# Feed-forward pipeline of a cross-attention layer: inverse roots as powers on GpSimd, affine part folded into weights, residual formed at output, six gather buffers, a new order

## The edit

- The hand-made inverse square root of VectorE (`inverse_root`, eleven small dependent operations, and more in front of it for A) is replaced by one power operation of GpSimd (`root`), between `spreads` (statistics) and `scales` (offsets) on VectorE. Other work may stand between the two.
- The gains g1 and g2 are multiplied into the up weights as these are split (`weight_high` on ScalarE, `weight_low` on VectorE, where GpSimd split the low parts before), and the offsets be1 and be2 go through the weights into the SiLU's bias (`column_bias`, 32 small matmuls). `turned` then has one ScalarE operation for each half where it had two.
- The residual of A is no longer made by ScalarE (`residual_rows`): its scale is applied as the block's output is added, its offset in `gated`, together with `dcw`.
- The gathers have six buffers, two of them in rows of `ya` that are not yet in use.
- The order of the blocks, `BLOCKS`, is the same, but each is now worked as a whole, where parts of A and B blocks alternated. The turns, statistics, combines and gathers are placed anew.

```diff
-TURNS = (("A", 0), ("A", 1), ("B", 0), ("A", 2), ("B", 1), ("L", 0), ("A", 3), ("B", 2), ("L", 1), ("B", 3), ("L", 2), ("L", 3))
+TURNS = (("A", 0), ("A", 1), ("B", 0), ("A", 2), ("B", 1), ("A", 3), ("L", 0), ("B", 2), ("B", 3), ("L", 1), ("L", 2), ("L", 3))
+YG = 6
...
+        def slot_rows(n):
+            i = n % YG
+            return yg[:, i, :, :] if i < 4 else ya[:, 4 * i - 8:4 * i - 4, :]
...
+            sp.wait_ge(bias_moved, 1)
...
-            def inverse_root(w):
...
-            def scales(kind, src, g):
...
+            def spreads(kind, g):
                 r = slice(4 * g, 4 * g + 4)
-                j = "ABL".index(kind)
-                statistics(src, g)
+                if kind == "A":
+                    dve.wait_ge(combined, 4 * g + 4)
+                statistics(ya if kind == "B" else x, g)
                 for n in range(4 * g, 4 * g + 4):
                     last = dve.bn_aggr(mv[:, n, :], st[:, n, :])
                 link(last)
-                link(dve.tensor_scalar(v8[:, 0:4], mv[:, r, 1], EPS, None, ALU.add))
+                last = dve.tensor_scalar(vA[:, 0, r], mv[:, r, 1], EPS, None, ALU.add)
                 if kind == "A":
-                    link(dve.reciprocal(u8[:, 0:4], v8[:, 0:4]))
...
-                    dve.tensor_tensor(ofN[:, j, r], ofA[:, r], y8[:, 4:8], ALU.mult).then_inc(scaled[kind], 1)
+                    last = dve.tensor_scalar(vA[:, 1, r], mv[:, r, 1], 1.0 + EPS, EPS * EPS, ALU.mult, ALU.add)
+                last.then_inc(spread[kind], 1)
+                dve.wait_ge(spread[kind], g + 1)
+            def scales(kind, g):
+                r = slice(4 * g, 4 * g + 4)
+                dve.wait_ge(rooted[kind], g + 1)
+                if kind == "A":
+                    dve.scalar_tensor_tensor(ofs[:, 0:2, r], mv[:, r, 0].unsqueeze(1).to_broadcast([P, 2, 4]), -1.0, scl[:, 0:2, r],
+                                             ALU.mult, ALU.mult).then_inc(scaled[kind], 1)
                 else:
-                    inverse_root(4)
-                    dve.tensor_copy(scN[:, j, r], y8[:, 0:4])
-                    dve.scalar_tensor_tensor(ofN[:, j, r], mv[:, r, 0], -1.0, y8[:, 0:4], ALU.mult, ALU.mult).then_inc(scaled[kind], 1)
+                    j = 1 + "ABL".index(kind)
+                    dve.scalar_tensor_tensor(ofs[:, j, r], mv[:, r, 0], -1.0, scl[:, j, r], ALU.mult, ALU.mult).then_inc(scaled[kind], 1)
                 dve.wait_ge(scaled[kind], g + 1)
...
-                    src = ps[:, 2 + c, :] if kind == "L" else tF[:, c, :]
-                    dve.tensor_tensor(xTL[:, c, g * 512:(g + 1) * 512], src, f32(xTH[:, c, g * 512:(g + 1) * 512]),
+                    dve.tensor_tensor(xTL[:, c, g * 512:(g + 1) * 512], ps[:, 2 + c, :], f32(xTH[:, c, g * 512:(g + 1) * 512]),
                                       ALU.subtract).then_inc(xT_low, 1)
...
-                dst = ya if kind == "A" else x
                 dve.wait_ge(down_done, FIRST + 4 * pos + 4)
-                if kind == "A":
-                    dve.wait_ge(rows_made, 4 * g + 4)
-                else:
+                if kind == "B":
                     dve.wait_ge(residual_added, g + 1)
                 for t in range(4):
+                    n = 4 * g + t
                     acc = ps[:, 4 + 2 * (pos % 2) + t // 2, (t % 2) * D:(t % 2 + 1) * D]
-                    dve.tensor_tensor(dst[:, 4 * g + t, :], acc, dst[:, 4 * g + t, :], ALU.add).then_inc(evac_done, 1)
+                    if kind == "A":
+                        dve.scalar_tensor_tensor(ya[:, n, :], x[:, n, :], scl[:, 0, n:n + 1], acc, ALU.mult, ALU.add).then_inc(evac_done, 1)
+                    else:
+                        dve.tensor_tensor(x[:, n, :], acc, x[:, n, :], ALU.add).then_inc(evac_done, 1)
                 dve.wait_ge(evac_done, 4 * (M_FA + pos + 1))
-                if kind == "A":
...
-                    scales("L", x, g)
+            def gated(g):
+                for n in range(4 * g, 4 * g + 4):
+                    dve.scalar_tensor_tensor(ya[:, n, :], ya[:, n, :], ofs[:, 0, n:n + 1], dcw[:, n, :], ALU.add, ALU.mult).then_inc(block_added, 1)
+                dve.wait_ge(block_added, 4 * g + 4)
+            def weight_low(kind, i):
+                raw, high, low, gain = {"A": (rawA[:, i, :, :], blocks(wH, 1 - i, True), blocks(wL, 1 - i, True), 0),
+                                        "B": (blocks(wS, 1 - i, True), fH[:, i, :, :], (fL0, fL1)[i], 4)}[kind]
+                dve.wait_ge(w_high, 1 + 2 * "AB".index(kind) + i + 1)
+                for k in range(2):
+                    c = slice(k * D, (k + 1) * D)
+                    dve.scalar_tensor_tensor(low[:, 0, c], raw[:, 0, c], cols[:, gain + k:gain + k + 1], f32(high[:, 0, c]), ALU.mult, ALU.subtract)
+                dve.tensor_tensor(low[:, 1, :], raw[:, 1, :], f32(high[:, 1, :]), ALU.subtract).then_inc(w_low, 1)
...
+            weight_low("A", 0)
+            weight_low("A", 1)
+            combine(0)
+            combine(1)
+            weight_low("B", 0)
+            weight_low("B", 1)
+            dve.wait_ge(bias_moved, 1)
+            dve.tensor_tensor(cb[:, :], ps[:, 1, 0:8], cols[:, 8:16], ALU.add).then_inc(columns_ready, 1)
+            combine(2)
+            combine(3)
+            spreads("A", 0)
+            scales("A", 0)
...
+            ffn_low("A", 0, 0)
+            combine(6)
+            ffn_low("A", 0, 1)
+            combine(7)
+            ffn_low("A", 0, 2)
+            spreads("A", 1)
+            ffn_low("A", 0, 3)
+            scales("A", 1)
+            block_out("A", 0)
+            turned_low("A", 1)
+            gated(0)
+            spreads("B", 0)
+            ffn_low("A", 1, 0)
+            scales("B", 0)
+            ffn_low("A", 1, 1)
+            combine(8)
+            ffn_low("A", 1, 2)
+            ffn_low("A", 1, 3)
+            turned_low("B", 0)
+            combine(9)
...
-            def residual_rows(g):
...
-                    act.activation(ya[:, n, :], x[:, n, :], ACT.Identity, scale=scA[:, n:n + 1], bias=ofA[:, n:n + 1]).then_inc(rows_made, 1)
+                    act.activation(dst[:, t, :], src[:, n, :], ACT.Identity, scale=scl[:, j, n:n + 1],
+                                   bias=ofs[:, j, n:n + 1]).then_inc(normed[kind], 1)
             def turned(kind, g):
                 i = TURNS.index((kind, g))
-                older = [q for q in range(i) if TURNS[q][0] != "L"]
                 for c in range(2):
                     act.wait_ge(xT_done, 8 + 2 * i + c + 1)
-                    high = xTH[:, c, g * 512:(g + 1) * 512]
...
-                        act.activation(high, ps[:, 2 + c, :], ACT.Identity, scale=scale, bias=bias).then_inc(xT_copied, 1)
+                    act.activation(xTH[:, c, g * 512:(g + 1) * 512], ps[:, 2 + c, :], ACT.Identity).then_inc(xT_copied, 1)
             def ffn_silu(kind, g, c):
                 n = FIRST + 4 * BLOCKS.index((kind, g)) + c
-                col = (8 if kind == "A" else 12) + c
+                col = (0 if kind == "A" else 4) + c
                 act.wait_ge(up_done, n + 1)
                 wait_low(act, n - 1)
-                act.activation(hF[:, n % 2, :], ps[:, n % 2, :], ACT.Silu, bias=cols[:, col:col + 1])
+                act.activation(hF[:, n % 2, :], ps[:, n % 2, :], ACT.Silu, bias=cb[:, col:col + 1])
                 act.wait_ge(down_done, n - 1)
-                act.activation(hH[:, n % 2, :], ps[:, n % 2, :], ACT.Silu, bias=cols[:, col:col + 1]).then_inc(silu_done, 1)
+                act.activation(hH[:, n % 2, :], ps[:, n % 2, :], ACT.Silu, bias=cb[:, col:col + 1]).then_inc(silu_done, 1)
+            def weight_high(kind, i):
+                raw, high, gain = {"A": (rawA[:, i, :, :], blocks(wH, 1 - i, True), 0),
+                                   "B": (blocks(wS, 1 - i, True), fH[:, i, :, :], 4)}[kind]
+                for k in range(2):
+                    c = slice(k * D, (k + 1) * D)
+                    act.activation(high[:, 0, c], raw[:, 0, c], ACT.Identity, scale=cols[:, gain + k:gain + k + 1])
+                act.activation(high[:, 1, :], raw[:, 1, :], ACT.Copy).then_inc(w_high, 1)
...
-            for i in range(2):
-                pool.wait_ge(w_high, 2 + i)
-                pool.tensor_tensor(blocks(wL, 1 - i, True), rawA[:, i, :, :], f32(blocks(wH, 1 - i, True)), ALU.subtract).then_inc(w_low, 1)
             pool.wait_ge(slots_done, TOPK + 1)
             for i in range(4):
                 pool.wait_ge(tile_stored[i], PAIRS // 4 * 16)
             def gather(n):
-                wait(pool, combined, n - 3)
+                wait(pool, combined, n - YG + 1)
                 for k in range(TOPK):
-                    pool.indirect_dma_start(yg[:, n % 4, k, :], None, ys_d, bass.IndirectOffsetOnAxis(ap=idG[:, n, k:k + 1], axis=0),
-                                            bounds_check=TILES * P - 1, oob_is_err=False).then_inc(gathered[n % 4], 16)
```

(248 more changed lines are left out.)

134 lines of the change are left out of this document (11 added, 123 removed).

## The computation

```python
def _layernorm(x, g, b):
    m = jnp.mean(x, axis=-1, keepdims=True)
    v = jnp.mean(jnp.square(x - m), axis=-1, keepdims=True)
    return (x - m) * jax.lax.rsqrt(v + EPS) * g + b

def _ffn(x, g, be, W1, b1, W2, b2):
    y = _layernorm(x, g, be)
    y = jax.nn.silu(y @ W1 + b1)
    y = y @ W2 + b2
    return y + x
...
xr = _ffn(x, g1, be1, W1a, b1a, W1b, b1b)
y = xr * dcwhz
y = _ffn(y, g2, be2, W2a, b2a, W2b, b2b)
return y
...
x = x + _L1_xattn_ref(ctx_1024, _layernorm(x, axis=-1), ...)
x = x + _L1_ffn_ref(_layernorm(x, axis=-1), ...)
```

## Where the time went without the edit

| | before |
|---|---|
| median of three runs (lowest, highest) | 1977.99 us (1974.35, 1978.93) |
| the profiled execution: its time, its span | 1975.1 us, 1973.3 us |
| busy over the span: PE, DVE, ACT, POOL | 85%, 64%, 26%, 24% |
| first gather issued, first row added to x | 645.0 us, 651.9 us |
| last block's matmuls end, last layer's first matmuls | 875.97 us, 887.5 us |

### Profiler output for the unedited kernel

One profiled execution on the slowest core, in us unless ns is written; L12 is line 12 of the kernel. 1 busy time (PEld: TensorE's weight loads), 2 busy tenths in 40 slices (PEclk: granted clock), 3 DMA queues, 4 the chain that ended last, 5 costly groups with the idle time before them and its releaser, 6 DMA issues.

```text
span 1973.3 us, 28728 instructions
## 1 busy us (share of the span) xinstructions
PE 1669.9 (85%) x9522; PEld 1434.5 (73%) x9522; DVE 1257.0 (64%) x2540; ACT 504.8 (26%) x848; POOL 473.7 (24%) x363
## 2 busy tenths in 40 slices
PE   4798534867888257759999999999999999999998
PEld 4796423425887146647888888888888888888887
DVE  4353479784566477545767676766666666767675
ACT  2444011212333245542211121212121212121121
POOL 1233324773780761000101010101010100101010
PEclk9898756987999577779999999999999999999999
DMA  9100001323775330000000000000000000000001
GB/s 367 39 1 11 17 0 40 131 70 98 241 235 156 100 96 22 1 16 17 32 16 32 16 32 16 31 17 18 30 16 32 16 32 16 32 16 32 16 0 43
DMA packets 53807, 106.00 MB, mean 54 GB/s; under 512 B 6512, under 2 KB 37808, under 8 KB 53744
## 3 DMA queue, kind: packets, MB, share of 16 engines
q1 hardware_dynamic: 21488, 63.21, 9.3%
q10 hardware_dynamic: 26112, 25.17, 4.1%
q0 software_dynamic: 6144, 16.79, 2.6%
HBM read 69.50 MB, written 35.65 MB: 53 GB/s over the span
## 4 chain that ended last, share of the span: by engine, by line
PE 77%; DVE 13%; ACT 3%; DMA 3%; issue 2%; SPq 1%; POOL 0%; ACTq 0%; DVEq 0%; POOLq 0%
PE ps L1598 36%; PE ps L1614 19%; PE ps L1692 3%; PE ps L1652 2%; DMA xl<-slots_in 2%; PE ps L1768 2%; PE ps L1491 2%; PE ps L1790 2%; DVE st L465 1%; PE ps L1711 1%; PE ps L1672 1%; DVE x L812 1%; PE ps L1547 1%; PE ps L1571 1%; PE ps L1492 1%
## 5 line engine op out<-in xcount | busy, mean ns | idle before, releaser
L1598 PE MATMUL ps<-xTH,wH 128*128 128x512 f32 x1024 | 401.7, 392 | 0.0
L1598 PE MATMUL ps<-xTH,wL 128*128 128x512 f32 x1024 | 401.5, 392 | 0.0
L1598 PE MATMUL ps<-xTL,wH 128*128 128x512 f32 x1024 | 398.4, 389 | 0.0
L1098 ACT ACTIVATE sg<-ps 128x512 f32<-128x512 f32 x264 | 158.1, 599 | 905.1 <-PE ps L1598 905.0
L960 DVE TENSOR_TENSOR hF<-sg,ps 128x512 f32<-128x512 f32 x256 | 175.9, 687 | 305.7 <-ACT sg L1098 305.7
L1365 POOL TENSOR_TENSOR wL<-wS,wH 128x1536 fp32r<-128x1536 f32 x32 | 112.4, 3514 | 963.0 <-ACT wH L1093 963.0
L1614 PE MATMUL ps<-wL,hH 128*128 128x256 f32 x1024 | 289.8, 283 | 0.0
L1614 PE MATMUL ps<-wH,hL 128*128 128x256 f32 x1024 | 289.7, 283 | 0.0
L1614 PE MATMUL ps<-wH,hH 128*128 128x256 f32 x1024 | 288.5, 282 | 0.5 <-DVE hL L969 0.5
L969 DVE TENSOR_TENSOR hL<-hF,hH 128x512 fp32r<-128x512 f32 x256 | 258.2, 1009 | 0.1
L979 DVE SCALAR_TENSOR_TENSOR x<-ps,cw,x 128x256 f32<-128x256 f32 x512 | 222.6, 477 | 1.0 <-PE ps L1614 1.0
(11 more groups left out here) (361 smaller groups left out, 2578.6 us busy)
## 6 DMA issues: line engine op xcount, KB each, us to landing
wS<-in_w SPq DMA_DIRECT2D x32, 768.0 KB, 4.4
slots_in<-qM SPq DMA_DIRECT2D x16, 768.0 KB, 14.3
eS<-in_wr SPq DMA_DIRECT2D x32, 384.0 KB, 3.8
xl<-slots_in ACTq DMA_DIRECT2D x48, 256.0 KB, 3.0
slots_out<-yo ACTq DMA_DIRECT2D x48, 256.0 KB, 3.4
x<-in_x SPq DMA_DIRECT2D x1, 2048.0 KB, 8.8
cx<-in_ctx SPq DMA_DIRECT2D x1, 2048.0 KB, 14.4
out<-x SPq DMA_DIRECT2D x4, 512.0 KB, 2.9
```

The source lines that it names most:

```text
L1098: act.activation(sg[:, b, :], ps[:, b, :], ACT.Silu).then_inc(silu_done, 1)
L1598: last = pe.matmul(ps[:, 2 * half + b, :], piece(w, s, slot, col, P), v[:, k, g * 512:(g + 1) * 512], start=q == 0, stop=q == 5)
```

## Measured

Run time went down by 1.6%.

The changed kernel takes 1945.22 us (median of four runs, 1942.05 to 1946.04) against 1976.95 us: a ratio of 0.9837 with a 95% interval of 0.982 to 0.9854, or 32 us less. The forecast was 1925 us with a range of 1908 to 1947, so the time lies in the range, 1.8 us inside its upper end.

The account below looks back on a forecast made before the run. TensorE bounds the kernel from 887 us on; between about 640 and 887 us the order of waits does, with neither TensorE nor VectorE full. Terms of minus 4, 17 and 32 us sum to minus 53: 1925 us, range 1908 to 1947.

Parts of the forecast that it names:

- Bound by the order of waits, not by an engine: Between about 640 and 887 us neither TensorE nor VectorE is full; the order of the waits sets the time.
- First term: Before block A0: GpSimd loses two 2.64 us weight splits, a power replaces a 3.1 us root; minus 4 us.
- Second term: Hole from 701 to 721 us: A1's statistics taken inside block A0, A1 starts right behind it; minus 17 us.
- Third term: Six blocks, 739 to 876 us: less work, chains hidden behind other blocks, 17.5 us each from 22.8; minus 32 us.
- Powers on GpSimd as a saving: In the blocks' chains: roots gone from VectorE, each GpSimd power estimated at 1 us plus hand-overs.
- The strongest case for the other side: GpSimd's ordered queue: twelve powers of some 8 us hold each normalisation, 84 us more, about 2009 us; slower 0.04.

## Review

### Why the prediction was right on the time and where its sum was off

**The cause.** The kernel was faster mainly because of the new order of work. With the order alone, on the old operations, it took 1950.9 us against 1977.8, 27 of the 32 us; with everything but the order it took 1965.4, 12 us. Blocks worked as a whole, with the statistics and turns of the coming group placed inside the running one, cut the way from block A1's first matmul to the last layer from 166.5 to 147.5 us and that from A0 to A1 from 38.5 to 24.0. TensorE, idle less of the time, also ran at a higher granted clock: from A1 to the last layer its 612 matmuls took 109.2 us at 0.86, where they had taken 115.5 at 0.78.

**The sum.** The forecast, 1925 us, had three terms of 4, 17 and 32 us, 53 in all; the traces have about 0, 14.5 and 19, and the medians 32. So the time, 1945.2, fell inside the range of 1908 to 1947 by 1.8 us only. The place of the gain was right; that the range still held the time, with one term missing and the largest too big by 13 us, owes something to its width.

**Bound by the order of waits, not by an engine: right.** The forecast said that neither TensorE nor VectorE was full between 640 and 887 us, and that the last layer would not move. It went from 1086 to 1085 us, and the order alone gave most of the gain while VectorE's work for it stayed nearly the same (130.3 us busy from A0 to the last layer, after 132.7).

**First term, minus 4 us ahead of the first block: wrong.** Two weight splits of 2.6 us were to leave GpSimd's queue, and a power was to take the place of a root of 3.1 us. From the last expert copy to A0's first matmul the traces have 45.1 us before and 45.3 after. Three steps failed. First, the splits lay mostly beside a wait that stayed: without them GpSimd waited for the last store of expert rows, and the first gather came only 1.5 us sooner (6.3 us after the last copy, where it was 7.8). Second, a power was put at 1 us plus hand-overs, an estimate that no trace showed, and was to start when its input was ready. It takes 1.7 to 2.2 us for A's 128x8 values (1.0 to 1.5 us for 128x4), and the first one waited 2.7 us behind gathers in GpSimd's ordered queue; from the end of the statistics to the offsets it is 4.9 us, where the root had 3.9. With the powers issued at least four gathers earlier the way to A0 is 43.0 us and the kernel took 1940.5 us, against 1945.2. Third, the last combine of group 0 starts 2.0 us later behind its gathers, while weight loads that used to come later run beside them (288 GB/s in those 8 us, where it was 103); this one is read from traces and no run tests it. The shorter turn gave 1.5 us back. The forecast also had the gathers pace 67 us, at 1.05 us each; issued back to back they come 1.31 us apart, the last one at 748 us in both kernels. (The profiled execution of the changed kernel also left the expert stage 4.6 us later, in code that the change doesn't touch; the same point lies anywhere from 635.5 to 641.9 us in eight traces, so that is no effect of the change.)

**Second term, minus 17 us for the hole from 701 to 721: near as a size, wrong as a separate saving.** The way from A0 to A1 fell by 14.5 us, and by 11.0 with the order alone. But when only A1's statistics and turn were moved ahead in the old kernel, A1 started 8.3 us earlier and the kernel took 1976.2 us against 1975.9, no change: VectorE's next split of hidden values came only 2.3 us earlier, behind statistics and combines that stood ahead of it in the old order. The gain at one hole counts only if the order behind it takes it on.

**Third term, 17.5 us a block where it was 22.8, minus 32 us, with the 11 us from the last block to the last layer unchanged: the mechanism was right and the size too large.** The seven blocks from A1 on took 18.8 us each (711.2 to 842.9) after 22.1 before (721.0 to 876.0), but the tail behind the last block grew from 11.5 to 15.8 us (842.9 to 858.7), so the layer behind A1's start became 19.0 us shorter. With the order alone it was 15.6 us shorter, so most of this term too is order. What the sum missed is a new collision. Each B power is followed in GpSimd's queue by a residual addition of 2.36 us, the last L power by a weight split of 3.4 us; VectorE's offset (minus the mean times the scale that the power gave, 0.16 us of work that the normalisation waits for) then lasts as long as they do. The eight offsets of B and L took 13.1 us instead of 1.3, five of them 2.3 to 3.3 us each. With GpSimd's large operations held back until the offsets were formed, and nothing else altered, the kernel took 1935.1 us, 10 less by the medians and 7.5 by the ratios to the kernel before. The way from A1 on was then 135.6 us, 30.9 less than before: 17.5 us a block, as forecast (710.4 to 832.9), and a tail of 13.1.

The Trainium skill, "SBUF — State Buffer", section "Who interferes with whom", says that a VectorE instruction with two inputs in SBUF (the on-chip memory of the tiles) contends with a GpSimd instruction that reads SBUF, and that one with at most one such input, outside the 2-port modes, doesn't. It calls the pair of ports that the two engines share an exclusive lock, and says that the order of issue decides which one blocks. The traces agree: the last offset (two such inputs) began 0.13 us after the weight split and ended within 0.01 us of it, while splits with one input from PSUM (where matmuls put their results) and statistics with one input kept 0.64 and 0.35 us each beside a residual addition of 2.38 us.

**Powers on GpSimd as a saving: wrong.** The sum counted the roots as gone. With the roots back on VectorE in the new kernel, all else as changed, it took 1939.0 us, some 6 us less than with the powers (the intervals overlap a little, so the sign is likely rather than sure). The strongest case for the other side, a power of 8 us and 2009 us in all, had the right place and the wrong size: a power takes 1.0 to 2.2 us, and queue and collision cost about 5 us and 8 to 10 us when each was taken away by itself. Whether the two add was not tried; nor were the folded weights, the residual at the output and the six buffers taken apart, which share the 12 us with the powers.

### What to carry to other kernels

A hole in TensorE's timeline is worth what the order behind it lets through: here the first move alone gave nothing and the whole new order 27 us. Which of the later moves it takes was not tried. Before small serial work goes from VectorE to GpSimd, look at what stands ahead of it in GpSimd's queue and, above all, what follows it there: a large two-input operation right behind the hand-over stretches the very operation that takes the result. Two waits that held such operations back gave 8 to 10 us here.

### What was not expected of the hardware

An operation of 128x4 values on VectorE took 2.3 to 3.3 us instead of 0.16 when GpSimd ran a large operation beside it, ending with it however small its own work. A GpSimd power of only 4 or 8 values a partition takes 1.0 to 2.2 us, six to thirteen times one VectorE operation of that size (0.16), so that eleven chained VectorE operations (2.2 us) are hardly slower than one power of 128x8 values (1.9, the median). And gathers issued back to back by GpSimd come 1.31 us apart though each is recorded as 1.00 us, the rest being issue time.
